# Unread matmuls on TensorE through the layer norms of a twelve-stage perceiver

### What does this kernel compute?

```python
def _layernorm(x, axis=-1, eps=1e-05):
    m = jnp.mean(x, axis=axis, keepdims=True)
    v = jnp.var(x, axis=axis, keepdims=True)
    return (x - m) / jnp.sqrt(v + eps)
# for each layer n = 0..3, in this order
x = x + cross_attention_n(_layernorm(x), ctx_512)
x = x + self_attention_n(_layernorm(x))
x = x + feed_forward_n(_layernorm(x))
```

### What does the change do?

TensorE gets matmuls of two constants (the bf16 identity against the bf16 masks, 256 columns) whose results nobody reads. Ahead of a norm's transposes it runs 20 of them, 8 more when the residual has been added, and 24 more when the statistics are done; f2 and f3 run 18 more when the second normalised tile is there. x0 and x3 have none; in x1 the 20 and 8 stand ahead of the product of loaded weights and the 24 behind it. Behind the transposes of the roped self-attentions stand 8 (14 in a1), and a1 has 20 and 26 more around the turning of its latent.

```diff
+            def unread(b, n):
+                for _ in range(n):
+                    pe.matmul(bank[b][:, 0:256], identb[:, :], maskb[:, :, :], start=True, stop=True)
+            def busy_adding(st):
+                b = 2 if st == "x2" else 0
+                unread(b, 20)
+                pe.wait_ge(sem("x_added"), TT * STAGES.index(st))
+                unread(b, 8)
+            def busy_norm(st):
+                pe.wait_ge(sem("stats_done"), TT * (before(st, "ln") + 1))
+                unread(2 if st == "x2" else 0, 24)
+                if st in ("f2", "f3"):
+                    pe.wait_ge(sem("xn_done"), TT * before(st, "ln") + 2)
+                    unread(0, 18)
             def norm_transposes(st):
                 n = before(st, "ln")
+                if st not in XL:
+                    busy_adding(st)
+                if st not in ("x0", "x3"):
+                    busy_norm(st)
                 for t in range(TT):
...
-                if xi:
+                if st == "x1":
+                    busy_adding(st)
+                elif xi:
                     pe.wait_ge(sem("x_added"), TT * STAGES.index(st))
                 rotated(st) if st == "x1" else folded(st)
...
                 if st == "a1":
+                    unread(7, 14)
                     pe.wait_ge(sem("xn_lo"), KT * (before(st, "xsplit") + 1))
                 else:
+                    unread(7, 8)
                     pe.wait_ge(sem("xn_hi"), KT * (before(st, "xsplit") + 1))
                 latent()
                 rope(0)
...
                 else:
+                    if st == "a1":
+                        unread(0, 20)
                     rope(1, 4)
                     if st == "a1":
                         turn_latent()
+                        unread(0, 26)
                     query(0)
...
+                busy_adding("f2")
+                busy_norm("f2")
                 turn_tokens(0)
...
+                busy_adding("f3")
+                busy_norm("f3")
                 turn_tokens(0)
```

### Where does the old version spend its time?

How to read it: one execution, slowest core, us unless ns; L and a number is a source line. 1 busy time by engine, 2 the same in 40 slices (tenths; PEclk the granted TensorE clock), 3 DMA queues, 4 the chain that set the end, 5 groups by cost and what they waited for, 6 DMA issues and landing times.

```text
span 2501.1 us, 35432 instructions
## 1 busy us (share of the span) xinstructions
PE 2317.3 (93%) x13163; PEld 1944.3 (78%) x13173; DVE 1535.2 (61%) x2566; ACT 1167.5 (47%) x2182; POOL 1081.3 (43%) x857
## 2 busy tenths in 40 slices
PE   7999998999998999999799898799779999988996
PEld 6899976887786779998688676688458999877883
DVE  5677745655225777774587755534744777447777
ACT  3467632443332346665344356444334666533433
POOL 2455522543444765552255307956201555224440
PEclk9999999999999999999899998899989999999998
DMA  7422221221333222215633253222043221423320
GB/s 256 159 93 98 85 86 35 71 63 39 88 96 145 85 76 83 68 52 178 191 108 119 71 178 101 78 89 77 17 167 106 68 80 56 158 80 103 95 83 17
DMA packets 87981, 244.01 MB, mean 98 GB/s; under 512 B 8868, under 2 KB 26276, under 8 KB 79505
## 3 DMA queue, kind: packets, MB, share of 16 engines
q1 hardware_dynamic: 75520, 186.82, 22.3%
q0 software_dynamic: 12304, 55.08, 6.7%
HBM read 211.43 MB, written 22.05 MB: 93 GB/s over the span
## 4 chain that ended last, share of the span: by engine, by line
PE 65%; DVE 20%; issue 7%; ACT 6%; DMA 1%; POOL 1%; ACTq 0%; SPq 0%; DVEq 0%; POOLq 0%
PE banks L781 14%; PE bank L781 11%; DVE arena L2376 7%; PE bank L986 5%; PE banks L1439 5%; PE bank L1165 5%; DVE arena_r L2483 4%; ACT arena_r L1636 3%; PE bank L1464 2%; PE banks L1136 2%; PE banks L982 2%; PE bank L1396 2%; PE banks L1120 2%; PE banks L1151 2%; PE banks L1150 2%
## 5 line engine op out<-in xcount | busy, mean ns | idle before, releaser
L3001 POOL TENSOR_TENSOR arena<-arena 128x1024 f32<-128x1024 f32 x192 | 363.8, 1895 | 430.5 <-DVE arena L2380 430.5
L781 PE MATMUL bank<-arena_r 128*128 128x256 f32 (+1 forms) x2747 | 446.1, 309 | 4.8 <-POOL arena_r L3065 2.5
L781 PEld LDWEIGHTS bank<-arena_r 128*128 128x128 f32 x2747 | 369.8, 190 | 25.9 <-issue 4.0
L1636 ACT ACTIVATE arena_r<-bank 128x512 fp32r<-128x512 f32 x448 | 264.0, 594 | 228.7 <-PE bank L948 170.4
L2483 DVE TENSOR_TENSOR arena_r<-bank,arena_r 128x512 fp32r<-128x512 f32 x384 | 263.5, 686 | 38.6 <-ACT arena_r L1636 37.8
L1636 ACT ACTIVATE arena<-banks 128x512 f32<-128x512 f32 (+3 forms) x274 | 156.5, 575 | 262.9 <-PE banks L781 73.8
L781 PE MATMUL banks<-arena_r,kv_r 128*128 128x512 f32 x768 | 256.2, 414 | 1.3 <-DVE arena L2436 1.3
L1654 ACT ACTIVATE arena<-banks,arena 128x1024 f32<-128x1024 f32 x192 | 214.5, 1117 | 76.3 <-DVE arena L2376 75.1
L2376 DVE TENSOR_REDUCE arena<-banks 128x1 f32<-128x1024 f32 x192 | 234.6, 1222 | 2.8 <-PE banks L781 1.0
L781 PE MATMUL banks<-arena_r 128*128 128x512 f32 (+1 forms) x901 | 226.2, 395 | 10.1 <-DVE arena_r L2579 3.0
L948 PE MATMUL bank<-const,arena 128*128 128x128 f32 x1536 | 229.6, 272 | 5.1 <-DVE kvT_r L2371 2.4
(11 more groups left out here) (329 smaller groups left out, 4406.0 us busy)
## 6 DMA issues: line engine op xcount, KB each, us to landing
arena_r<-kvx SPq DMA_DIRECT2D x32, 1024.0 KB, 5.0
kvx<-arena_r SPq DMA_DIRECT2D x8, 2048.0 KB, 6.7
wo<-in_o_a SPq DMA_DIRECT2D x64, 256.0 KB, 2.6
wq_pair<-in_o_x SPq DMA_DIRECT2D x48, 320.0 KB, 4.6
wq<-in_q_a SPq DMA_DIRECT2D x48, 256.0 KB, 2.7
wq_pair<-in_q_x SPq DMA_DIRECT2D x16, 704.0 KB, 4.0
wq_pair<-in_q_x SPq DMA_DIRECT2D x8, 1216.0 KB, 5.4
arena<-in_q_x SPq DMA_DIRECT2D x8, 1216.0 KB, 5.5
```

Of the source, the lines that this page charges most:

```text
L781: m = pe.matmul(out, w, a, start=start and n == 0, stop=stop and n == len(parts) - 1)
L1636: act.activation(out, in_, ACT.Copy).then_inc(sem(name), 1)
L3001: pool.tensor_tensor(probs[n % 4], probs[n % 4], xinv[n % 4].broadcast_to([P, LK]), ALU.mult).then_inc(sem("normed_x"), 1)
```

### How long did it take before?

| | |
|---|---|
| time, median of 3 runs | 2500.29 us (2498.9 to 2503.01) |
| time of the profiled execution | 2502.9 us |
| its span | 2501.1 us |
| mean granted TensorE clock | 0.97 |
| TensorE matmul busy | 2317.3 us (93%) |
| VectorE busy | 1535.2 us (61%) |
| ScalarE busy | 1167.5 us (47%) |
| GpSimd busy | 1081.3 us (43%) |
| chain that ended last | TensorE 65%, VectorE 20%, issue 7%, ScalarE 6% |

### What happened to the run time?

About level: a run takes 0.46% less time than it did.

| | before | after |
|---|---|---|
| time, median of six runs each | 2502.85 us (2498.9 to 2508.01) | 2492.55 us (2488.89 to 2495.37) |
| time of the profiled execution | 2502.9 us | 2493.66 us |
| its span | 2501.1 us | 2491.9 us |
| mean granted TensorE clock | 0.970 | 0.988 |
| TensorE matmul busy | 2317.3 us (93%) | 2367.5 us (95%) |

The ratio after to before is 0.9954, with a 95% interval of 0.9937 to 0.9971.

A forecast was written before the change was run, and what follows sets the result against it. TensorE waits for VectorE at the norms; that wait stays, and the low clock behind it can go. Stage gains of 1 to 3 us, less 3 us in x1, make 10 to 11 us: 2490 us, range 2481 to 2500.

The forecast's parts named there:

- An added matmul costs 0.11 us, and 52 about fill a gap: In the norms' waits: 256 columns estimated at 0.11 us; twenty, eight and 24 make 5.7 us, about the gap.
- The rotated cross-attention (x1) loses 3 us: At x1's norm: transposes stand behind a 7.2 us load wait, and 24 matmuls run after it; 3 us lost.
- The first feed-forward (f0) wins nothing: At f0's norm: no gain, as the clock is already low when the burst of added matmuls begins.
- The packed cross-attention (x2) wins 2.5 us: In x2, behind its norm's added matmuls: a gain of 2.5 us from the clock.
- The first roped attention (a0) wins 3 us, the second (a1) 2.5 us: a0: 1.3 us at the transposes, 1.8 us or more behind; a1: about 2.5 us, its latent's waits filled too.
- The rest, 1 to 1.5 us each: Grouped and last roped attention 1 us each, gated feed-forward behind the second attention 1.5, two quantised feed-forwards 1 each.
- The chance of an end on the other side: At several norms: 52 matmuls at low clock cost up to 11 us, holding up transposes; 2507 us; chance of slower 0.06.

### Why was the prediction right?

The forecast was 2490 us, 10 to 11 us of gain from the 2500.29 us known then; the medians of six runs each differ by 10.3 us and the profiled spans by 9.2 us. The main cause is TensorE's clock. The added matmuls keep the engine running while VectorE works out a norm, and the granted clock over the first roped attention's transposes is 1.00 instead of 0.50, so sixteen transposes take 1.91 us instead of 3.68 us. Over the whole execution it is 0.988 instead of 0.970. The cause was shown by taking the matmuls out and leaving the new waits in: the granted clock was 0.970 again, and the ratio to the kernel before was 0.9995 (0.9981 to 1.001), where the changed kernel has 0.9954 (0.9937 to 0.9971).

Of TensorE's clock the Trainium skill says the same (TensorE: Matmul & The Clock Gate, Part 1): the default state is throttled, and activity releases it. The trace agrees, with 0.50 behind a gap of 5.0 us and 1.00 behind one filled with 52 matmuls.

Point by point. A stage's time is counted on VectorE, from the joining of its norm's statistics to that of the next norm. There is one trace of each kernel: the one before, the changed one, and four experiments, of which one keeps the new waits without any added matmul. A burst is the run of added matmuls at a norm; "without bursts" stands for the kernel before and that of the waits alone.

- *An added matmul costs 0.11 us, and 52 about fill a gap.* Right: 0.109 us in the trace. TensorE's waits in front of the transposes fell from 39.6 us to 1.9 us, with 2.9 us more between the added matmuls, and in the first roped attention VectorE's chain from the joined statistics to the last normalised tile stayed at 4.5 us.
- *The rotated cross-attention (x1) loses 3 us, because 24 matmuls run behind a wait for loaded weights when the tokens are ready.* Right in mechanism: those 24 took 4.45 us, mostly at the low clock, and the stretch went from 441.7 to 444.5 us. Its size was read against one lucky execution. In three traces without its burst the stretch took 441.7, 442.2 and 444.1 us, in three with it 444.4 to 444.5 us, so the loss is 1.8 us between the means, and the time with x1's burst taken out (ratio 0.9951, 0.9933 to 0.9968) can't be told from the changed kernel's.
- *The first feed-forward (f0) wins nothing, its clock being low as its burst begins.* Wrong: 148.1 and 148.9 us without bursts, 146.5 to 147.6 us in the four traces with them. The last twelve products ahead of the burst took 5.04 us, at the low clock, but the 52 behind them took 5.85 us, the same as in the first roped attention. The step that failed was to carry the low clock over into the burst: the clock was back by its start.
- *The packed cross-attention (x2) wins 2.5 us.* Not shown. Its first scores came 2.6 us earlier, as forecast, and then the stretch ended 0.9 us longer than before. The step that failed was to let the gain run on to the stage's end: TensorE waits there for VectorE's normalising multiplications, and these met GpSimd's multiplications of the int8 weights in another phase, so that three of them took 3.3 to 3.6 us instead of at most 1.3 us and TensorE's waits for them went from 7.3 to 10.3 us. With GpSimd's multiplications left out none took over 0.92 us, the waits were 6.8 us, and the stretch took 89.6 us instead of 96.9 us; about half of that fall is the waits, the rest TensorE's own work at a higher granted clock (0.98 for 0.95). It is chance as much as loss: two other traces with the same x2 code took 93.0 and 93.5 us, the first of them with two such holds, and the two without bursts took 95.9 and 91.5 us. So neither a gain nor a loss of x2 from the bursts is shown.
- *The first roped attention (a0) wins 3 us, the second (a1) 2.5 us.* Measured 1.9 and 1.3 us between the traces of the kernel before and the changed one. In a0 3.4 us were won up to a later wait of 2.1 us for a weight's low part, where the clock now fell: the eight products behind it took 3.60 us, and 2.12 us before. Without the eight added matmuls behind the transposes 3.4 us were won up to that wait too, the products behind it took 2.11 us, and a0 took 219.8 us, 1.8 us less than in the changed kernel. But a0 took 221.2 us with no added matmul and the new waits alone, 223.6 us in the kernel before and 221.6 to 221.8 us with all of them, so the size of its gain is not shown. In a1 2.5 us were won up to its first values, and 1.4 us of that went into a wait for GpSimd's rope. Over all traces a1 has 210.9 to 212.4 us with all added matmuls and 212.1 and 215.0 us with none, which overlap.
- *The rest, 1 to 1.5 us each.* The last roped attention (a3) won 0.7 us or more in every trace (227.0 and 227.1 us without bursts, 226.2 to 226.3 us with them). The grouped attention and the second feed-forward moved by more than their forecast between traces of kernels with the same bursts there (167.8 to 169.7 us and 84.2 to 88.1 us). The int8 feed-forward took 52.6 to 54.0 us with its bursts and 53.6 and 54.0 us without. The ternary one, 52.7 us after the change, took 54.3 us in three other traces with its bursts and 53.7 us before. The single gains of these four are not shown.

So the sum was right while several of its terms were not: between the traces of the kernel before and the changed one misses of 1 to 3.5 us on either side cancelled. That the total came so close is luck in that part. The whole gain and its cause are shown; stage by stage the traces show only the gains of f0 and of the last roped attention and the loss of x1. The chance of an end on the other side, bursts that hold up transposes at several norms, came about at one norm alone.

### What carries over to other kernels?

Where TensorE waits some microseconds for another engine and runs cold behind it, unread matmuls in the wait buy the clock back, if they end by the time the data arrive: put them in front of every other wait of that stretch, not behind one. Take their worth as a mean over executions, since how long the clock stays low behind a gap varies, test each group of them by itself (the eight behind the first roped attention's transposes showed no gain), and count only what the next wait for another engine leaves of it. A stage that starts earlier meets its neighbours in another phase; look there first when a gain is given back.

### What did the runs show of the hardware?

How long the clock stays low is not fixed by the gap and the work behind it: behind the same wait of 7.2 us the first eight products of the rotated cross-attention took 3.72 us in the trace of the waits alone and 2.06 us in that of the kernel before, with the same work on TensorE there. Executions of one kernel differ too: in ten runs with the waits alone the mean granted clock was 0.967 in the longest (2508.53 us) and 0.975 in the shortest (2495.66 us). The Trainium skill notes of a kernel's start that the same kernel's count of cold matmuls varies from run to run (TensorE: Matmul & The Clock Gate, Part 1).

VectorE's multiplication of two SBUF tiles takes 0.69 us alone and 3.31 us in x2 when four of GpSimd's multiplications begin 0.02 us ahead of it. The Trainium skill says that a VectorE instruction with two SBUF inputs contends with a GpSimd instruction that reads SBUF, and that whichever issues first makes the other block (SBUF — State Buffer, Who interferes with whom). The trace agrees that VectorE is held. It goes further in one point: the Trainium skill has the hold last for the whole instruction, and here VectorE ended 0.55 us after the last of four in a row. In another point it does not agree, by the starts that the profile records: a VectorE multiplication that began 0.23 us ahead of GpSimd's four was held as well and took 3.55 us.
